# Placing edges with 128-row stationary and 102-column moving operands, six fetches in a row, and 3128 columns in the max layers

**Trace summary.** One profiled execution on the slowest core, in us unless ns is written; L12 is line 12 of the kernel. 1 busy time (PEld: TensorE's weight loads), 2 busy tenths in 40 slices (PEclk: granted clock), 3 DMA queues, 4 the chain that ended last, 5 costly groups with the idle time before them and its releaser, 6 DMA issues.

```text
span 2255.9 us, 43982 instructions
## 1 busy us (share of the span) xinstructions
PE 1732.5 (77%) x17157; PEld 1195.5 (53%) x17157; DVE 1463.5 (65%) x4213; ACT 1091.1 (48%) x1767; POOL 923.7 (41%) x955
## 2 busy tenths in 40 slices
PE   0002699993888836888831899999998799999998
PEld 0001699992444423444421566666665566666666
DVE  2996877833999927999927555555554455555554
ACT  0003000004877706877601566666666566666665
POOL 4000000005777244777340555555552555555553
PEclk9997555556999967999966899999999899999999
DMA  1002000005777415777510533333321532333322
GB/s 46 0 0 71 1 1 12 1 4 193 263 258 255 170 48 194 247 263 252 174 45 22 191 109 95 108 108 94 108 84 31 190 110 93 110 101 101 108 86 61
DMA packets 99952, 248.76 MB, mean 110 GB/s; under 512 B 29610, under 2 KB 60168, under 8 KB 96986
## 3 DMA queue, kind: packets, MB, share of 16 engines
q1 hardware_dynamic: 62280, 169.38, 20.9%
q0 software_dynamic: 37456, 76.49, 12.6%
HBM read 212.08 MB, written 33.72 MB: 109 GB/s over the span
## 4 chain that ended last, share of the span: by engine, by line
PE 45%; issue 21%; DVE 19%; POOL 10%; DMA 3%; ACT 1%; SPq 1%; DVEq 0%; ACTq 0%; POOLq 0%
PE ps L2021 20%; PE ps L2007 13%; DVE acc L2329 8%; POOL ring L1770 7%; PE ps L2031 6%; PE ps L2044 4%; POOL ends L1777 2%; DVE ring L2312 1%; DVE run_f L2094 1%; PE ps L1971 1%; DMA rows<-ring 1%; DVE hot_ring L2298 1%; DVE add_f L2092 1%; POOL raw L1745 1%; DVE pick_f L2097 1%
## 5 line engine op out<-in xcount | busy, mean ns | idle before, releaser
L1887 ACT CAST R<-ps 128x384 bf16<-128x384 f32 x1500 | 621.6, 488 | 363.5 <-PE ps L2007 363.5
L1971 PE MATMUL ps<-hot_ring,h_parts 128*128 128x400 bf16 x2400 | 441.8, 335 | 94.2 <-DVE acc L2329 56.9
L2021 PE MATMUL ps<-M,R 128*128 128x200 bf16 x4500 | 474.0, 251 | 1.4 <-issue 1.4
L2021 PEld LDWEIGHTS ps<-M,R 128*128 128x128 bf16 x4500 | 358.4, 98 | 161.1 <-issue 155.2
L1770 POOL DMA_INDIRECT ring<-table,list_idx x352 | 346.4, 984 | 147.4 <-issue 106.9
L1787 POOL DMA_INDIRECT RL<-table,lidx_t x250 | 236.7, 947 | 415.4 <-PE ps L2031 359.9
L1971 PEld LDWEIGHTS ps<-hot_ring,h_parts 128*128 128x128 bf16 x2400 | 221.9, 98 | 314.2 <-issue 126.1
L2406 DVE COPY S<-ps 128x200 f32<-128x200 f32 x250 | 91.8, 367 | 445.2 <-PE ps L2031 445.2
L2007 PE MATMUL ps<-h_parts,hot 128*32 128x384 bf16 x6000 | 337.9, 332 | 44.4 <-issue 22.4
L2329 DVE TENSOR_TENSOR acc<-acc,ps 128x1600 f32<-128x1600 f32 x196 | 354.9, 1813 | 5.2 <-PE ps L1971 5.1
L1790 POOL DMA_INDIRECT RL<-table,lidx_t x250 | 266.6, 1066 | 77.3 <-issue 77.3
(11 more groups left out here) (255 smaller groups left out, 1167.4 us busy)
## 6 DMA issues: line engine op xcount, KB each, us to landing
v_ring<-V_d SPq DMA_DIRECT2D x100, 781.2 KB, 6.4
v<-lane_d SPq DMA_DIRECT2D x62, 768.0 KB, 4.2
rows<-ring SPq DMA_DIRECT2D x22, 1000.0 KB
RL<-table,lidx_t POOLq DMA_INDIRECT x500
ring<-table,list_idx POOLq DMA_INDIRECT x352
table<-h_parts SPq DMA_DIRECT2D x2, 2304.0 KB
table<-sum_st SPq DMA_DIRECT2D x1, 1536.0 KB
table<-h_m SPq DMA_DIRECT2D x1, 1536.0 KB
```

The lines of the kernel that those rows point to most:

```text
L1887: act.copy(R[:, n % RRING, :], ps[:, n % GRING, 0:3 * D]).then_inc(r_ready, 1)
L1971: mm = pe.matmul(ps[:, 4 * half + n, 0:400], h_parts[:, i, part, :], hot_ring[:, kk % HRING, c:c + 400], start=(part == 0), stop=(part == 2))
L2021: mm = pe.matmul(ps[:, 6, 0:NKEYS], R[:, n % RRING, part * D:(part + 1) * D], M[:, ww % MRING, q, :], start=(q == 0 and part == 0), stop=F ...
```

**Old kernel.**

| | us | share of the span |
|---|---|---|
| median of 3 runs | 2261.27 | |
| the profiled execution, its own time | 2257.62 | |
| its span | 2255.9 | 100% |
| TensorE matmuls busy | 1732.5 | 77% |
| TensorE weight loads busy | 1195.5 | 53% |
| VectorE busy | 1463.5 | 65% |
| ScalarE busy | 1091.1 | 48% |
| GpSimd busy | 923.7 | 41% |

**Task.**

```
def _sage_conv_max(x, src, dst, W_l, W_r, b, num_nodes):
    aggr = segment_max(x[src], dst)                 # 3125 x 128
    out = aggr @ W_l + b + x @ W_r
    return out / max(norm(out), EPS)

def _rgcn_layer(x, W, SW, b, src, dst, rel):
    xt = einsum('nd,rde->rne', x, W)
    agg = segment_sum(xt[rel, src], dst)
    return relu(agg + x @ SW + b)

h = max(layernorm(x), 0)
h = relu(_sage_conv_max(h, ...)); h = relu(_sage_conv_max(h, ...)); x = x + h
h = max(layernorm(x), 0)
h = _rgcn_layer(h, ...);          h = _rgcn_layer(h, ...);          x = x + h
```

**Modification.** Three places change. In the placing, each matmul has all of the first 128 columns of the one-hot buffer as its stationary operand and the last 102 columns up to the end of the wanted ones as its moving operand, so that some columns are multiplied that nobody reads; a bank holds five windows instead of six or seven, the banks are used in turn through all eight, and ScalarE copies out only the wanted columns. In the max layers the one-hots, the fetch and the maximum go over 3128 columns (eight banks of 391) instead of 3200. In the sum layers the six fetches of a window stand in a row, then the six scatters and the rest of the window before.

```
-WSPLIT = ((0, 7), (7, 6), (13, 6), (19, 6))
+PARTS, PW, MOVING = 5, 5, 102
+HOT_ROWS = HI_ROWS + 2 * LPL
+BANK_N = 391
+HALF_N = 4 * BANK_N
+NC = 2 * HALF_N
...
# TensorE, placing
             for sg in range(2 * GRP):
                 pe.wait_ge(hots_ready, sg + 1)
-                width = NB + LPL if sg < GRP else 2 * LPL
+                end = HI_ROWS + (NB + LPL if sg < GRP else 2 * LPL)
                 buf = hots[sg % 2]
-                for i, (v0, n) in enumerate(WSPLIT):
-                    if sg >= 2:
-                        pe.wait_ge(scat_out, 4 * (sg - 2) + i + 1)
-                    for v in range(n):
+                for i in range(PARTS):
+                    at = PARTS * sg + i
+                    if at >= 8:
+                        pe.wait_ge(scat_out, at - 7)
+                    for v in range(PW):
                         for j in range(JJ):
-                            c = j * GW + v0 + v
-                            mm = pe.matmul(ps[0:HI_ROWS, 4 * (sg % 2) + i, v * width:(v + 1) * width],
-                                           buf[:, 0:HI_ROWS, c], buf[:, HI_ROWS:HI_ROWS + width, c],
+                            c = j * GW + i * PW + v
+                            mm = pe.matmul(ps[:, at % 8, v * MOVING:(v + 1) * MOVING],
+                                           buf[:, 0:P, c], buf[:, end - MOVING:end, c],
                                            start=(j == 0), stop=(j == JJ - 1))
                     mm.then_inc(scat_full, 1)
...
# VectorE, one-hots of a group
-                    step(equal(lo_at + NB, lo, 0, LPL))
+                    step(equal(lo_at + NB, lo, 0, P - HI_ROWS - NB if sg < 2 else LPL))
...
# TensorE, max layers (VectorE's maximum alike)
-                                c = HALF_N * half + n * 400
-                                mm = pe.matmul(ps[:, 4 * half + n, 0:400], h_parts[:, i, part, :],
-                                               hot_ring[:, kk % HRING, c:c + 400], start=(part == 0), stop=(part == 2))
+                                c = HALF_N * half + n * BANK_N
+                                mm = pe.matmul(ps[:, 4 * half + n, 0:BANK_N], h_parts[:, i, part, :],
+                                               hot_ring[:, kk % HRING, c:c + BANK_N], start=(part == 0), stop=(part == 2))
...
# TensorE, sum layers
-                def scatter_second(w):
-                    for q in range(BATCH, CHUNKS):
+                def scatters(w):
+                    for q in range(CHUNKS):
                         scatter(w, q)
                     scatter_rest(w)
 
                 for w in range(NW):
-                    if w >= WGROUP and w % WGROUP == 1:
+                    for q in range(CHUNKS):
+                        gather(w, q)
+                    if w > WGROUP and w % WGROUP == 1:
                         close(w // WGROUP - 1)
-                    for q in range(BATCH):
-                        gather(w, q)
                     if w:
-                        scatter_second(w - 1)
-                    for q in range(BATCH, CHUNKS):
-                        gather(w, q)
-                    for q in range(BATCH):
-                        scatter(w, q)
-                scatter_second(NW - 1)
+                        scatters(w - 1)
+                scatters(NW - 1)
```

More of the change, by code:

```diff
@@ L1302 @@
 GRP, GW = 5, 25
+PARTS, PW, MOVING = 5, 5, 102
+SLOT_CHUNKS = 2 * GRP * PARTS
 GC = JJ * GW
 HI_ROWS = 2 * NT + 3 * LPH
+HOT_ROWS = HI_ROWS + 2 * LPL
 LCAP = 176
 NPAD = NT * P
-HALF_N = NPAD // 2
+BANK_N = 391
+HALF_N = 4 * BANK_N
+NC = 2 * HALF_N
 SLABS = 2 * NT
 PK_ROWS, PK_W = 1629, 64
-WSPLIT = ((0, 7), (7, 6), (13, 6), (19, 6))
 FIELDS = ("lane", "tile", "b", "cell", "mhi", "mlo", "c", "key", "shi", "slo")
@@ L1319 @@
 RRING, MRING, GRING, LSLOTS = 12, 2, 6, 4
-BATCH = CHUNKS // 2
 WGROUP = 16
@@ L1474, in build @@
         with ExitStack() as scope:
-            hots = [sb(scope, "hots0", [P, HI_ROWS + 2 * LPL, GC], BF16)]
+            hots = [sb(scope, "hots0", [P, HOT_ROWS, GC], BF16)]
             ft = {f: sb(scope, f"t_{f}", [P, GRP, JJ, GW], BF16) for f in FIELDS}
-            hots.append(sb(scope, "hots1", [P, HI_ROWS + 2 * LPL, GC], BF16))
+            hots.append(sb(scope, "hots1", [P, HOT_ROWS, GC], BF16))
             max_st = sb(scope, "max_st", [P, NW * (NB + LPL)], BF16)
@@ L1498, in build @@
             with ExitStack() as scope:
-                v_ring = sb(scope, "v_ring", [P, VRING, NPAD], BF16)
-                hot_ring = sb(scope, "hot_ring", [P, HRING, NPAD], BF16)
-                dist = sb(scope, "dist", [P, NPAD], BF16)
+                v_ring = sb(scope, "v_ring", [P, VRING, NC], BF16)
+                hot_ring = sb(scope, "hot_ring", [P, HRING, NC], BF16)
+                dist = sb(scope, "dist", [P, NC], BF16)
                 acc = sb(scope, "acc", [P, NPAD])
@@ L1610, in fast_sp @@
             store_table(0, h0)
-            sp.wait_ge(scat_out, 4 * GRP)
+            sp.wait_ge(scat_out, PARTS * GRP)
             sp.dma_start(V_d[:, :], V_st[0:SLABS, :, :].rearrange("p w b -> p (w b)")).then_inc(lists_out, 16)
@@ L1619, in fast_sp @@
             sp.dma_start(lists[0:NW, :, :], left_d.rearrange("f w h l -> w f (h l)")).then_inc(lists_in, 16)
-            sp.wait_ge(scat_out, 8 * GRP)
+            sp.wait_ge(scat_out, SLOT_CHUNKS)
             sums = sum_st[0:HI_ROWS, :].rearrange("p (w c) -> p w c", c=2 * LPL)
@@ L1652, in fast_sp @@
             sp.wait_ge(prep_done, 1)
-            sp.wait_ge(pads_clear, 2)
+            sp.wait_ge(pads_clear, 3)
             sp.dma_start(x2[:, 0:FT, :], x_tiles[:, :, :]).then_inc(x2_in, 16)
@@ L1756, in fast_pool @@
             pool.memset(x2[:, FT, :], 0.0).then_inc(pads_clear, 1)
-            pool.memset(v_ring[:, :, NODES:NPAD], 0.0).then_inc(pads_clear, 1)
+            pool.memset(v_ring[:, :, NODES:NC], 0.0).then_inc(pads_clear, 1)
+            pool.memset(acc[:, NC:NPAD], 0.0).then_inc(pads_clear, 1)
             pool.wait_ge(zero_out, 16 * 6)
@@ L1830, in fast_act @@
                 kind, g = sg // GRP, sg % GRP
-                for i, (v0, n) in enumerate(WSPLIT):
-                    at = 4 * sg + i
+                for i in range(PARTS):
+                    at = PARTS * sg + i
                     act.wait_ge(scat_full, at + 1)
-                    w0 = g * GW + v0
+                    w0 = g * GW + i * PW
+                    full = ps[0:HI_ROWS, at % 8, 0:PW * MOVING].rearrange("p (v c) -> p v c", c=MOVING)
                     if kind == 0:
[L1836 to L1839, removed]
+                        b_at, lo_at = MOVING - NB - LPL, MOVING - LPL
+                        act.copy(V_st[:, w0:w0 + PW, :], full[:, :, b_at:lo_at])
+                        act.copy(left_st[:, w0:w0 + PW, :], full[:, :, lo_at:MOVING]).then_inc(scat_out, 1)
                     else:
-                        if at == 4 * GRP:
+                        if at == PARTS * GRP:
                             act.wait_ge(table_out[0], 32)
                         width = 2 * LPL
-                        act.copy(sum_st[0:HI_ROWS, w0 * width:(w0 + n) * width],
-                                 ps[0:HI_ROWS, 4 * (sg % 2) + i, 0:n * width]).then_inc(scat_out, 1)
+                        act.copy(sum_st[0:HI_ROWS, w0 * width:(w0 + PW) * width].rearrange("p (v c) -> p v c", c=width),
+                                 full[:, :, MOVING - width:MOVING]).then_inc(scat_out, 1)
             def max_layer(l):
@@ L1860, in max_layer @@
                     act.activation(hot_ring[:, kk % HRING, :], dist[:, :], ACT.Relu, bias=one_c[:, :], scale=-1.0).then_inc(hot_a, 1)
-            act.wait_ge(pads_clear, 2)
+            act.wait_ge(pads_clear, 3)
             max_layer(0)
@@ L1869, in fast_act @@
             split(3, h_m[:, :, :], rest_m[:, :, :])
-            act.wait_ge(pads_clear, 3)
+            act.wait_ge(pads_clear, 4)
             def sum_layer(m):
@@ L1887, in sum_layer @@
                         act.copy(R[:, n % RRING, :], ps[:, n % GRING, 0:3 * D]).then_inc(r_ready, 1)
-                        if w >= WGROUP and w % WGROUP == 1 and q == 3:
+                        if w > WGROUP and w % WGROUP == 1 and q == CHUNKS - 1:
                             close(w // WGROUP - 1)
@@ L1932, in fast_pe @@
                 pe.wait_ge(hots_ready, sg + 1)
-                width = NB + LPL if sg < GRP else 2 * LPL
+                end = HI_ROWS + (NB + LPL if sg < GRP else 2 * LPL)
                 buf = hots[sg % 2]
-                for i, (v0, n) in enumerate(WSPLIT):
-                    if sg >= 2:
-                        pe.wait_ge(scat_out, 4 * (sg - 2) + i + 1)
-                    for v in range(n):
+                for i in range(PARTS):
+                    at = PARTS * sg + i
+                    if at >= 8:
+                        pe.wait_ge(scat_out, at - 7)
+                    for v in range(PW):
                         for j in range(JJ):
-                            c = j * GW + v0 + v
```

(15 more changed lines are left out.)

**Estimate beforehand.** TensorE was taken to bound placing (VectorE after the change) and the sum layers, VectorE's merge the max layers. 2261 - 60 (placing) - 40 (sum layers) - 8 (max layers) = 2153 us, range 2120 to 2212.

**After the run.** New time over old: 1.0282, so slower.

The changed kernel took 2324.86 us (2323.89 to 2325.18, 4 runs) against 2261.09 us before (4 runs): the ratio is 1.0282, 95% interval 1.0267 to 1.0298. It is 64 us slower. Its profiled execution spans 2322.9 us at a mean granted clock of 0.856.

The account below looks back on a forecast made before the run.

Parts of the forecast that it names:

- The placing, forecast 60 us shorter: Placing of edges: at most 64 ns a load and matmul at 2.4 GHz, TensorE ending near 440 instead of 504.5 us.
- the equal rates before: Placing: 57 and 64 moved columns both give 127 ns, so the 68-column load or cycle count sets it, not data moved.
- The way to slower that was named: Placing: strided load grows with its columns to 239 ns at half clock, 224 us more, about 2437 us; slower had 0.05.
- The clock was expected to rise: Placing: wide dense matmuls would bring the granted clock from 0.50 to 1.00 (2.4 GHz), allowing some stretches at half.
- a clock that stays at half: Placing: if the clock stays at half and a pair still takes 127 ns, the kernel is near 2213 us.
- VectorE as the new bound: Placing: with TensorE at 13 us a group, VectorE's one-hots, about 18.9 us a group, become the bound.
- The sum layers, forecast 40 us shorter within 29 to 59: Sum layers: merging two blocks each into one saves 0.115 to 0.235 us a window on never-idle TensorE, 250 windows.
- The max layers, forecast 8 us shorter: Max layers: VectorE's merge, 1813 ns for 1600 columns, falls some 40 ns with 1564, 200 times.

**Why the prediction was wrong.**

The prediction was 2153 us, faster with a chance of 0.93; the kernel took 2324.86 us and is 2.8% slower.

**The placing, forecast 60 us shorter, became 116 us longer. This is the step that failed.** It held that the rate before (which it read as 127 ns a pair at both 57 and 64 moved columns; 258.2 us over 2000 pairs are 129) had nothing to do with the data moved, and took the new pair, at most 64 ns, after the sum layers' matmuls, 85 ns for 200 columns at 2.4 GHz. Those read contiguous columns; these read one column every 200 elements. Measured by itself, in rows of 200 such pairs ahead of the placing, a pair with 128 columns loaded and 102 moved takes 187 ns with both strided and 183 with only the moving operand strided, but 85 with only the load strided, all at a granted clock of 0.50. The main cause of the slower kernel is that the moving operand grew from 57 or 64 to 102 strided columns, each about 1.8 ns: the real pair went from 129 to 187 ns, 2000 times 58 ns are 116 us, and the placing went from 258.2 to 374.4 us. On a chip where the kernel before took 2259.34 us, the changed kernel with the load put back to 68 columns and 102 still moved stayed slow (2317.59 us); with 128 loaded and 57 or 64 moved it took 2179.96 us, and with both put back 2207.22 us.

**What the equal rates before meant.** That 57 and 64 columns gave the same rate was read rightly as far as it goes: something else bound that pair. It was the load of 68 strided columns, also 1.8 ns a column, which runs beside the matmul; the longer of the two sets the pair. Measured in the same way, a pair of 68 loaded and 64 moved took 129 ns with both strided, 126 with only the load strided and 116 with only the moving operand strided. But a term that is hidden at 64 columns need not be hidden at 102. Once a full load of 128 columns took the load out of the way, 57 and 64 columns gave 109 and 121 ns. The Trainium skill, SBUF — State Buffer, section "Door 1: The DMA port swizzle", says that each access that goes on to a new 16-byte line pays a penalty, and that eight bf16 elements share one; with 200 elements between columns every column is on a new line, and the trace agrees in direction: 187 ns strided against 85 with the moving operand contiguous, both at a granted clock of 0.50. No run here has another stride.

**The way to slower that was named had the wrong operand.** It let the strided load grow with its columns to 239 ns at 128. Up to 127 columns it does: 127 loaded columns took 237 ns a pair. At 128 it does not: with a contiguous moving operand the whole pair took 85 ns at the same granted clock of 0.50, so that the load took no more. The Trainium skill, TensorE: Matmul & The Clock Gate, section "Weight-path perf modes — Fast Weight Load (FWL) and DoubleRow", has a fast load switched on for exactly 128 columns of a type other than fp32, packed or strided; by that rule 128 are quicker than 127, and the runs agree. The wide stationary operand alone is worth 27 us (2179.96 against 2207.22 us with 68 columns loaded and the same moved); the placing then lasts 233.2 us (245.4 to 478.6) instead of 258.2.

**The clock was expected to rise and stayed at 0.50 (1.2 GHz) through the whole placing.** This did not matter for the time. Right after a row of contiguous pairs the same strided pair ran at a granted clock of 1.00 for its first 24 matmuls, and took 186 ns, against 187 at 0.50. A pair with 128 strided columns loaded and 102 contiguous ones moved did gain from the clock, 85 ns at 0.50 and 62 at 1.00. So the low clock is not why the strided pairs are slow. The prediction had priced a clock that stays at half with the pair still at 127 ns, 2213 us in all: the clock did stay, and the pair did not.

**VectorE as the new bound** fell with the rest: it waited 132.7 us for one-hot buffers, 40.4 us before, always for TensorE.

**The sum layers, forecast 40 us shorter within 29 to 59, were 52 us shorter in the trace.** The mechanism held: TensorE was busy in all of a stretch of 100 us there (1650 to 1750), and one change between fetches and scatters and one back are saved a window, 3.47 to 3.25 us, that is 0.22 us where the upper end had been 0.235. Done alone in the kernel before, the order gave 2209.59 against 2263.73 us. The forecast of 40 us counted 0.16 us a window, that is less than half of the change back from scatter to fetch; nearly all of it was saved.

**The max layers, forecast 8 us shorter, gave 3 us alone in the kernel before** (2260.52 against 2263.73 us, ratio interval 0.9971 to 0.9991), and nothing in the trace of the changed kernel: from the first to the last maximum 580.8 us, 580.0 before. The term was mis-sized by giving both layers VectorE's pace. VectorE's maximum did fall from 1813 to 1777 ns, but only the first layer follows it, and ended 5 us sooner. In the kernel before, 61.7% of the chain through the second layer is GpSimd's row fetches and 10.5% VectorE's maximum; that layer gave the 5 us back.

The corrected sum from the traces: 2261 + 116 - 52 + 1 = 2326 us, 1 us from the measured median.

**What to carry to other kernels.**

Price a matmul by how its operands are read, not only by their sizes, and take the price from a row with the same stride. An operand that hides behind a slower one shows no cost in the profile; before it is widened, work out what it would cost alone. When two kinds of matmul alternate on a TensorE that is never idle, count the changes of kind in the timeline: two row lengths of the same kind give the fixed price of a change (12 fetches took 0.60 us and 24 took 1.09 us, so that a further 12 cost 0.49 and the change 0.11).

**What the runs showed of the hardware.**

- A strided moving operand (bf16, 200 elements between columns) costs about 1.7 to 1.9 ns a column: 108, 121 and 187 ns a pair for 57, 64 and 102 columns under a full load. It is the same at both clocks (186 ns at a granted clock of 1.00, 187 at 0.50), while a pair with 102 contiguous columns moved went from 85 ns at 0.50 to 62 at 1.00.
- A strided load costs as much a column up to 127 columns (129 ns a pair for 68, 237 for 127, at a granted clock of 0.50), and runs beside the matmul. A full 128-column strided load fits in a pair of 85 ns at that clock and of 62 ns at 1.00; with both operands contiguous the pair takes 48 ns at 1.00.
- TensorE can be busy in all of a stretch and yet stay at 0.50: strided pairs did for 374 us. Contiguous pairs of the same shapes brought 1.00.
- A change from fetches on 32 columns of the array to full matmuls and back costs 0.22 us.
